# A graph attention network: GpSimd waits for landed gathers ahead of every second group

**Profiler page.** One profiled execution on the slowest core, in us unless ns is written; L12 is line 12 of the kernel. 1 busy time (PEld: TensorE's weight loads), 2 busy tenths in 40 slices (PEclk: granted clock), 3 DMA queues, 4 the chain that ended last, 5 costly groups with the idle time before them and its releaser, 6 DMA issues.

```text
span 8151.5 us, 124611 instructions
## 1 busy us (share of the span) xinstructions
PE 5132.9 (63%) x35216; PEld 4261.1 (52%) x35216; DVE 4813.0 (59%) x13239; ACT 4458.5 (55%) x10887; POOL 4949.8 (61%) x4933
## 2 busy tenths in 40 slices
PE   5777777777776755555555565665555655655546
PEld 3666666666665444444444454534444544545444
DVE  4555555655655755565656556665565655656566
ACT  3555555555555455555555555645565555655546
POOL 4666666666666366666666666646666666666640
PEclk6777777777777666666666666656666666666666
DMA  4323333333333322222222222232222222222221
GB/s 126 86 78 84 86 87 87 91 83 87 86 86 85 95 55 55 56 55 55 54 55 55 55 54 55 53 94 55 54 54 55 55 54 54 55 54 55 54 54 48
DMA packets 454122, 549.90 MB, mean 67 GB/s; under 512 B 196815, under 2 KB 358549, under 8 KB 446135
## 3 DMA queue, kind: packets, MB, share of 16 engines
q0 software_dynamic: 154752, 327.15, 16.2%
q1 hardware_dynamic: 299319, 222.17, 9.7%
HBM read 491.36 MB, written 57.50 MB: 67 GB/s over the span
## 4 chain that ended last, share of the span: by engine, by line
POOL 28%; issue 23%; another core or an unknown queue 14%; DVE 12%; PE 9%; ACT 8%; DMA 6%; POOLq 0%; DVEq 0%; SPq 0%; ACTq 0%
POOL xl_g L654 28%; DMA xl_g<-xl_tab,idx 5%; ACT dist L877 3%; PE PS L749 2%; DVE z L1156 2%; ACT distT L902 2%; PE PS L687 2%; DVE am L1163 2%; DVE msg L1249 1%; PE PS L716 1%; PE PS L742 1%; ACT ST L904 1%; DVE relu_logit L1172 1%; PE PS L704 1%
## 5 line engine op out<-in xcount | busy, mean ns | idle before, releaser
L654 POOL DMA_INDIRECT xl_g<-xl_tab,idx x4836 | 4812.9, 995 | 2652.0 <-issue 1768.0
L749 PE MATMUL PS<-msg,S 128*128 128x137 f32 x9672 | 1770.0, 348 | 860.9 <-DVE msg L1249 545.6
L902 ACT ACTIVATE distT<-PS,neg_p 128x512 f32<-128x512 f32 x1302 | 846.3, 650 | 2411.8 <-remote 1665.6
L749 PEld LDWEIGHTS PS<-msg,S 128*128 128x128 f32 x9672 | 1599.4, 245 | 988.2 <-issue 918.7
L1156 DVE TENSOR_TENSOR z<-PS,xl_g 128x528 f32<-128x528 f32 x1302 | 864.4, 664 | 1997.4 <-remote 1229.0
L716 PE MATMUL PS<-xr_w,ST 128*128 128x132 bf16 x14508 | 1568.6, 280 | 114.2 <-issue 56.4
L877 ACT ACTIVATE dist<-node_row,neg_dst 128x128 f32<-128x128 f32 x4836 | 1534.5, 386 | 0.0
L716 PEld LDWEIGHTS PS<-xr_w,ST 128*128 128x128 bf16 x14508 | 1362.4, 130 | 211.2 <-issue 160.0
L704 PE MATMUL PS<-rel,sel 26*128 26x128 bf16 x4836 | 651.0, 271 | 1211.0 <-ACT distT L902 729.3
L704 PEld LDWEIGHTS PS<-rel,sel 26*128 26x128 bf16 x4836 | 353.2, 112 | 1490.7 <-ACT distT L902 826.2
L1163 DVE SCALAR_TENSOR_TENSOR am<-z,att_relu 128x512 f32<-128x512 f32 x1302 | 852.7, 655 | 6.5
(11 more groups left out here) (202 smaller groups left out, 4229.6 us busy)
## 6 DMA issues: line engine op xcount, KB each, us to landing
xl_g<-xl_tab,idx POOLq DMA_INDIRECT x4836
ea<-edge_attr SPq DMA_DIRECT2D x62, 1248.0 KB
xr_w<-xr_tab SPq DMA_DIRECT2D x186, 99.0 KB
xr_tab<-S SPq DMA_DIRECT2D x30, 495.0 KB, 3.5
dst_r<-dst SPq DMA_DIRECT2D x744, 13.0 KB
node_row<-node_id SPq DMA_DIRECT2D x186, 64.0 KB
xl_tab<-xl_g SPq DMA_DIRECT2D x30, 330.0 KB, 3.6
st_old<-state SPq DMA_DIRECT2D x124, 68.0 KB
```

The lines of the kernel that those rows point to most:

```text
L654: pool.indirect_dma_start(xl_g[:, q, t, :], None, xl_tab[:, :], bass.IndirectOffsetOnAxis(idx[:, q, t:t + 1], 0))\
L749: last = pe.matmul(agg_ps, S[:, q, t, :], msg[:, t, :], start=t == 0, stop=t == TILES - 1)
L902: act.activation(distT[:, (q + g) % 2, 0:n], spread_ps[:, 0:n], ACT.Abs, bias=neg_p[:, 0:1]).then_inc(spread_read, 1)
```

**Timings so far.**

- time, median of 3 runs (us): 8160.64 (8156.39 to 8189.1)
- profiled execution's own time (us): 8153.32
- its span (us): 8151.5
- GpSimd busy: 4949.8 us (61%)
- of it the gathers (line 654): 4836, 4812.9 us, 995 ns each
- VectorE busy: 4813.0 us (59%)
- TensorE busy: 5132.9 us (63%)
- ScalarE busy: 4458.5 us (55%)
- granted TensorE clock, mean share of full speed: 0.671
- the gathers' DMA queue, share of 16 engines: 16.2%

**Task.**

```python
xl = (x @ Wl + bl).reshape(n, heads, outc)
e_feat = leaky_relu(xl[src] + (x @ Wr + br).reshape(n, heads, outc)[dst], 0.2)
logits = einsum('ehc,hc->eh', e_feat, att)
m = segment_max(logits, dst, num_segments=n)
a = exp(logits - m[dst])
a = a / segment_sum(a, dst, num_segments=n)[dst]
out = segment_sum(xl[src] * a[:, :, None], dst, num_segments=n)
```

**Change tried.** GpSimd's wait for the landings of earlier gathers stands ahead of groups 2, 4 and 6 only, and there covers the two groups before. Groups 1, 3 and 5 follow the group before after the wait for the message buffer alone. The number, order, size and semaphores of the gathers stay as they are.

```diff
                         for g, tiles in enumerate(GROUPS):
                             pool.wait_ge(msg_done[g], pairs * (2 * stage) + 2 * i + (q + 1))
                             pool.sem_inc(spacer, 1)
-                            if g:
-                                pool.wait_ge(most_gathered[g - 1], (pairs * (2 * stage) + 2 * i + (q + 1)) * (16 * (len(GROUPS[g - 1]) - 1)))
+                            for before in range(max(g - 2, 0), g) if g % 2 == 0 else ():
+                                pool.wait_ge(most_gathered[before], (pairs * (2 * stage) + 2 * i + (q + 1)) * (16 * (len(GROUPS[before]) - 1)))
                                 pool.sem_inc(spacer, 1)
                             for t in tiles:
                                 pool.indirect_dma_start(xl_g[:, q, t, :], None, xl_tab[:, :],
```

**Effect.** Slower: a run takes 18.0% more time than it did.

The changed kernel takes 9657.48 us (median of 9 runs, 9626.04 to 9690.88) against 8183.82 us (median of 10) for the kernel before: a ratio of 1.180, 95% interval 1.178 to 1.183. It is slower by 18%, where about 4% faster was forecast.

What follows compares the result with a forecast made beforehand. GpSimd's gathers were taken to set the edge loop's pace. Removing three 0.85 us pauses per item saves 475 us over 186 items; about two thirds arriving gives 8160 - 320 = 7840 us, between 7690 and 8080.

Steps and rivals of the forecast that it cites:

- what the pauses cost GpSimd: Ahead of groups 1, 3 and 5: three removed pauses of 0.85 us, 2.55 us per item, 475 us over 186 items.
- The pauses that stayed: The three remaining pauses per item were expected not to grow after eight gathers; after six the pause was 1.08 us.
- what GpSimd saves should move the end, until VectorE's messages bind: Edge loop: GpSimd sets the pace, so its saving shortens the run; about two thirds of 475 us was counted.
- VectorE's 335.9 us in front of `z`: Edge loop, 2000 us stretch: VectorE, which consumes the gathers, stood this long, taken as support for GpSimd setting the pace.
- The growth of the message wait: GpSimd's waits for message buffers, met by 9 items in 51, would grow, so about two thirds of 475 us arrives.
- the way to the slower side: Unpaused gathers slowed by those in flight: 150 ns on each of 4836 costs 725 us, about 8410 us; slower: 0.08.

**Why the prediction was wrong.**

**Main cause.** The change took three of the six gaps of about 1.1 us per item out of GpSimd's stream of gathers, and while gathers follow one another at 0.30 us, TensorE's signals of finished work come late. VectorE's messages come late in turn, and GpSimd waits for them: 2229.7 us in all, against 96.7 us before. That the gaps decide is shown by the runs: with a 1.24 us gap put back at the same three places, made by a memset and not by a wait for landings, the kernel took 8134 us, the time before (ratio 0.9998, 0.9983 to 1.0014). That TensorE's signals are what comes late is shown by the trace's times of semaphore updates in the changed kernel: beside gathers 1141 of 1735 came over 1 us after the end that the profile shows for TensorE's work, and with GpSimd at rest none of 1573. VectorE's and ScalarE's own signals came at most 0.013 us after their instruction's end. VectorE's waits in front of `z` that such a signal of TensorE ended, and for which the profile names no releaser, grew from 1229.0 us to 2224.7, and ScalarE's in front of `distT` from 1665.6 to 3553.7.

**Right: what the pauses cost GpSimd.** The three pauses were priced at 475 us of GpSimd's time over the run, and its idle time on landings and "issue" fell by 598.5 us. The pauses that stayed were expected not to grow after eight gathers in a row; in one item of the second layer they took 1.06, 1.12 and 1.08 us, as before.

**Failed: "what GpSimd saves should move the end, until VectorE's messages bind".** VectorE's 335.9 us in front of `z`, in 2000 us of the kernel before and marked as ended by a releaser unseen, were read as a wait for gathered rows. VectorE waits there for a TensorE result too, and by the times of semaphore updates TensorE's signal ended all 335.9 us; some 332 us of them lay after TensorE's work had ended by the profile. Rows that landed last ended only 78.1 us in front of `z` in the same stretch. In one item of the changed kernel, `z` of the last group started 37 us after its last rows had been gathered and 12 us after TensorE's matmul. The kernel before gave another hint: ScalarE stood 1665.6 us for an unseen releaser, though it uses no gathered row. So GpSimd did not set the pace by its gathers alone; its pauses let the others go on. The growth of the message wait, put at a third of the saving (about 155 us), was 2133.0 us.

**Failed: the way to the slower side.** It was named as gathers that slow down, by 150 ns each, beside those in flight, which gave about 8410 us. One gather took 982 ns on average, less than the 995 ns before; the loss was in the waits for TensorE's signals and for the messages, and the time came out 1250 us above that figure.

**What was ruled out.** Taking turns through the two buffers: a memset at three places per item, which only slows GpSimd, took the time back to 8134 us, and a single pause per item, which saves GpSimd still more, cost 10081 us. The wait for landings as such: the memset that took the time back waits for none. The bytes: rows of 16 bytes instead of 528 took 9885 us. Any other instruction between two gathers: one of 0.12 us, with a gap of only 0.31 us, took 9635 us. Gathers and VectorE in each other's way: `z` took 663 ns and `msg` 643 ns, against 664 and 642 before. On that, the Trainium skill, "SBUF — State Buffer", section "Who interferes with whom", names one place of contention among the engines, the port pair that VectorE and GpSimd share, and gives TensorE ports of its own. VectorE's unchanged times agree that this pair is not at work here.

**Made unlikely.** That GpSimd only has to be slowed, wherever: three memsets in one place, which add some 1.7 us to an item, left 9236 us, where three separate ones, which add 2.8 us, left 8134.

**What stays open.** Why TensorE's signals are late beside gathers, and whether TensorE finishes late or only its signal is held, since the profile models a matmul's end. TensorE itself does stand at times: in the middle of a group of matmuls that waits for nothing it paused for over 0.2 us 268 times (188.5 us) in the changed kernel beside gathers, and never after GpSimd had been at rest for 2.5 us. A gap is not the only way out either: before the change 891 of the 1671 signals over 1 us late came during a gather, and 620 in pauses of 0.7 to 2.5 us, which made up 17% of the time. Which part of a gather does it, GpSimd's writing of the transfers or the packets and landing signals that follow, was not tried. The run with rows of 16 bytes left the number of packets as it was, and a gap of 1.1 to 1.24 us is also about the time in which the transfers in flight land: a gather's last packets end 1.2 us after its instruction. So the runs don't tell a gap in GpSimd's work from a gap in its packets. Only the memsets at three places were measured more than once; the other runs of this kind were single ones, with differences of 14% and more from the kernel before.

**What to carry to other kernels.**

A wait that looks like pure cost on the busiest engine can be what lets the others run: before taking it out, look up in the timeline when the instruction behind an "unseen releaser" had ended, and what the other engine was doing in between. Where GpSimd issues a long stream of indirect DMAs beside TensorE, try a gap of about a microsecond every few gathers, and spread the gaps out rather than joining them; here that was worth 1500 us of 9657. Time saved on such an engine (here 598 us) is no gain if the others' hand-offs become slower (here 2133 us more of waiting for them).

**What was not expected of the hardware.**

TensorE's signals came within 0.015 us of the end that the profile models with GpSimd at rest, and 3.8 us after it in the median beside gathers, a tenth of them 12 us or more, with VectorE's instruction times unchanged. The gaps mattered by place and length: 0.31 us at three places did nothing (9635 us), 1.24 us at the same three brought back everything (8134 us), and 2.81 us at one place less than a third (9236 us). The bytes did not matter: 10.21 MB were no faster than 327.15 MB.
